# Expert layer of a graph and mixture-of-experts model: a loop over triples of 384 tokens with every product in fp32r parts, an inverse table for the gathers, and gelu evaluated twice

**Profiler page.** The page is one execution under the profiler, slowest core; times in us unless marked ns, Lnnn a source line. Parts: engine busy times, 40 slices in busy tenths (PEclk is TensorE's granted clock), DMA queues, the critical chain, the costliest instruction groups (busy, mean ns, idle before and its releaser), DMA issues. The chain is left out here.

```text
span 1254.5 us, 15894 instructions
## 1 busy us (share of the span) xinstructions
PE 1053.5 (84%) x5373; PEld 755.6 (60%) x5373; DVE 578.5 (46%) x1472; ACT 269.2 (21%) x582; POOL 171.6 (14%) x155
## 2 busy tenths in 40 slices
PE   1799999999999505999999999717899989899828
PEld 0355558744444205989988989613577866666526
DVE  4887760135443502554535545365441034845554
ACT  0232230111000103432332333102201122312230
POOL 0000103000000073340412415142000000000000
PEclk9799999999999757999999999958999997989959
DMA  8500012000000355163145145254001000000012
GB/s 273 214 1 1 1 61 93 2 1 0 1 0 1 142 140 185 52 235 124 55 162 185 49 169 187 69 152 150 1 2 34 1 1 1 1 1 2 1 43 82
DMA packets 41311, 90.11 MB, mean 72 GB/s; under 512 B 10379, under 2 KB 11460, under 8 KB 41246
## 3 DMA queue, kind: packets, MB, share of 16 engines
q1 hardware_dynamic: 23970, 49.64, 11.3%
q0 software_dynamic: 15968, 37.05, 9.1%
q10 hardware_dynamic: 1308, 2.56, 0.8%
HBM read 65.79 MB, written 23.41 MB: 71 GB/s over the span
## 5 line engine op out<-in xcount | busy, mean ns | idle before, releaser
L1036 PEld LDWEIGHTS bank<-slot_c,w_sb 128*128 128x128 f32 x1536 | 177.3, 194 | 3.0 <-DVE slot_c L1075 1.2
L1036 PE MATMUL bank<-slot_c,w_sb 128*128 128x128 f32 x1536 | 177.6, 277 | 0.8 <-DVE slot_c L1075 0.8
L1066 ACT ACTIVATE hid<-bank,b_sb 128x128 f32<-128x128 f32 x192 | 70.5, 367 | 203.1 <-PE bank L1036 202.9
L980 POOL TENSOR_TENSOR w_lo<-w_sb,w_hi 128x512 fp32r<-128x512 f32 x64 | 79.9, 1280 | 217.5 <-ACT w_hi L1054 217.5
L1085 DVE CAST hid_hi<-hid 128x128 fp32r<-128x128 f32 x192 | 62.3, 325 | 54.6 <-ACT hid L1066 54.6
L1045 PE MATMUL bank<-w_hi,hid_hi 128*128 128x512 f32 x192 | 77.2, 402 | 0.0
L1045 PE MATMUL bank<-w_lo,hid_hi 128*128 128x512 f32 x192 | 75.1, 391 | 0.0
L1045 PE MATMUL bank<-w_hi,hid_lo 128*128 128x512 f32 x192 | 74.8, 389 | 0.0
L242 PE MATMUL bank<-w_kv,xn_c 128*125 128x512 f32 x160 | 73.0, 599 | 0.0
L1323 PE MATMUL bank<-xn_c,qi 128*128 128x250 f32 x320 | 69.4, 380 | 2.8 <-PEq L1228 2.8
L1323 PEld LDWEIGHTS bank<-xn_c,qi 128*128 128x128 f32 x320 | 61.6, 193 | 10.7 <-issue 3.2
(11 more groups left out here) (302 smaller groups left out, 1791.3 us busy)
## 6 DMA issues: line engine op xcount, KB each, us to landing
w_sb<-in_L_ffn_w POOLq DMA_DIRECT2D x12, 2048.0 KB, 11.1
w_sb<-in_L_ffn_w SPq DMA_DIRECT2D x4, 2048.0 KB, 10.4
slots_x<-zeros SPq DMA_DIRECT2D x14, 512.0 KB, 5.6
slot_r<-slots_x SPq DMA_DIRECT2D x25, 256.0 KB, 2.8
slots_y<-y_sb SPq DMA_DIRECT2D x24, 256.0 KB, 2.0
out_x<-x_res SPq DMA_DIRECT2D x10, 250.0 KB
x_res<-in_x ACTq DMA_DIRECT2D x2, 1120.0 KB
w_kv<-in_L_mix_w_qkv SPq DMA_DIRECT2D x1, 2048.0 KB, 8.3
```

Of the source, the lines that this page charges most:

```text
L980: nc.gpsimd.tensor_tensor(w2_lo[:, e % 2, f], w2_sb[:, e % 2, f], w2_hi[:, e % 2, f].bitcast(F32), ALU.subtract).then_inc(s_wlo, 1)
L1036: ins = nc.tensor.matmul(hid_p[:, f % 4], w1_sb[:, q, b, f * P:(f + 1) * P], slot_c[:, b], start=b == 0, stop=b == KB - 1)
L1066: nc.scalar.activation(hid[:, f], hid_p[:, f % 4], ACT.Gelu, bias=b1_sb[:, q, f:f + 1]).then_inc(s_gelu, 1)
```

**Starting point.**

| what | value |
|---|---|
| time, median of 3 runs (lowest to highest) | 1261.58 us (1259.54 to 1265.62) |
| the profiled execution: time, span | 1256.42 us, 1254.5 us |
| TensorE, VectorE, ScalarE, GpSimd busy in the span | 84%, 46%, 21%, 14% |
| TensorE busy in 501 to 808 us, granted clock | 301.25 of 307 us, 1.00 |
| granted clock in 448 to 478 us, where TensorE does nothing | 0.50 |
| hidden products (L1036), busy | 177.6 us |
| gelu of 128 columns (L1066), one | 367 ns |
| cast of 512 columns of w2 on ScalarE (L1054), one | 617 ns |
| load of 2048 KB of weights, issue to landing | 11.1 us |
| last second product starts, its eviction ends | 806.37 us, 807.58 us |

**Task.**

```python
scores = softmax(xf @ gate_w + gate_b)
top_w, top_i = top_k(scores, 2)
top_w = top_w / top_w.sum(axis=-1, keepdims=True)
combine = zeros((T, 8)).at[arange(T)[:, None], top_i].add(top_w)
for e in range(8):
    h = gelu(xf @ w1[e] + b1[e], approximate=False)      # 512 -> 1024
    out = out + combine[:, e:e + 1] * (h @ w2[e] + b2[e])  # 1024 -> 512
```

**Patch.** The slots of 128 become triples of 384 tokens of one expert, and the loop runs over triples instead of over experts and slots; each triple loads and splits its own w1 and w2. The rows are no longer scattered ahead of the loop: they are stored in order (rows_d) by plain transfers in the stage before, 20 one-hot products on TensorE invert the table of places, and GpSimd gathers the rows of each triple by it. The hidden product is no longer fp32 but three fp32r products of 384 columns. ScalarE evaluates gelu twice on the same bank, once rounded to the fp32r high part and once in fp32, and VectorE subtracts. The results are scattered to rows in order of token and choice, and layer 1 reads them with plain loads. The zero fill of the slot tables is gone. The core of the diff:

```diff
-SLOTS = (2 * N - E0) // SLOT + E0 + 1
-SLOTS_SURE = 2 * N // SLOT + 1
+PARTS = 3
+TRI = PARTS * SLOT
+TRIPLES = (2 * N - 1) // TRI + E0
+SUBS = PARTS * (TRIPLES + 1)
...
+            hid_p = bank[:, 0:2, 0:TRI]
+            y_p = bank[:, 2:4, :]
+            turn_p = bank[:, 4:8, 0:TRI]
+            W1_ORDER = [(h, b) for h in range(2) for b in range(KB)]
+            BY_POOL, BY_DVE = (0, 1, 2, 4, 5, 6), (3, 7)
...
+            def load_w1(sp, source):
+                for j in range(4):
+                    h, k = j // 2, 2 * (j % 2)
+                    sp.dma_start(w1_in[:, k:k + 2, h * D:(h + 1) * D], source[:, k:k + 2, h * D:(h + 1) * D]).then_inc(s_w1in[h], 16)
+            def w1_piece(tensor, h, b):
+                return tensor[:, b, h * D:(h + 1) * D]
+            def w1_high(act, n):
+                for h, b in W1_ORDER:
+                    if b == 0:
+                        act.wait_ge(s_w1in[h], 32 * n)
+                    nc.scalar.copy(w1_piece(w1_hi, h, b), w1_piece(w1_in, h, b)).then_inc(s_w1hi, 1)
+            def w1_low(eng, engine, h, b, done, n):
+                eng.wait_ge(s_w1hi, 8 * n - 8 + 4 * h + b + 1)
+                engine.tensor_tensor(w1_piece(w1_lo, h, b), w1_piece(w1_in, h, b), w1_piece(w1_hi, h, b).bitcast(F32),
+                                     ALU.subtract).then_inc(done, 1)
+            def gather(pool, part):
+                pool.indirect_dma_start(out=slot_r[:, part], out_offset=None, in_=rows_d,
+                                        in_offset=bass.IndirectOffsetOnAxis(ap=gather_now[:, part:part + 1], axis=0)
+                                        ).then_inc(s_xl, 16)
...
+                        for n in range(2 * NT):
+                            pe.wait_ge(s_spot, n // NT + 1)
+                            ins = nc.tensor.matmul(bank[:, 3, 0:SUBS], hot_spot[:, n], hot_part[:, n],
+                                                   start=n == 0, stop=n == 2 * NT - 1)
+                        ins.then_inc(s_inv_t, 1)
...
+                        chain(V.tensor_tensor(hot_part[:], smallc[0:TP, 192:192 + SUBS].unsqueeze(1).to_broadcast(wide),
+                                              part_no[:].rearrange("p c t -> p (c t)").unsqueeze(2).to_broadcast(wide), ALU.is_equal))
+                        V.tensor_tensor(hot_part[:], hot_part[:], smallc[0:TP, 168:168 + 2 * NT].unsqueeze(2).to_broadcast(wide),
+                                        ALU.mult).then_inc(s_part, 1)
+                        for c in range(2):
+                            V.tensor_tensor(hot_spot[:, c * NT:(c + 1) * NT],
+                                            smallc[0:TP, 256:256 + P].unsqueeze(1).to_broadcast([TP, NT, P]),
+                                            spot[:, c].unsqueeze(2).to_broadcast([TP, NT, P]), ALU.is_equal).then_inc(s_spot, 1)
...
+                        dve.wait_ge(s_inv_t, 1)
+                        chain(V.tensor_scalar(token[:], bank[:, 3, 0:SUBS], ROUND, None, ALU.add))
+                        chain(V.tensor_scalar(token[:], token[:], ROUND, 1.0, ALU.subtract, ALU.subtract))
+                        chain(V.tensor_scalar(wrap[:], token[:], float(N), -float(N), ALU.is_ge, ALU.mult))
+                        V.scalar_tensor_tensor(gather_i[:], token[:], 0.0, wrap[:], ALU.max, ALU.add).then_inc(s_ids, 1)
...
-                        pool.wait_ge(s_pl, 1)
-                        for i in range(NT):
-                            for c in range(2):
-                                pool.indirect_dma_start(
-                                    out=slots_x, out_offset=bass.IndirectOffsetOnAxis(ap=place_i[:, c, i:i + 1], axis=0),
...
+                        pool.wait_ge(s_ids, 1)
+                        nc.gpsimd.tensor_copy(gather_now[:], gather_i[:, 0:PARTS]).then_inc(s_now, 1)
+                        pool.wait_ge(s_now, 1)
+                        pool.wait_ge(s_rows, 64)
+                        for part in range(PARTS):
+                            gather(pool, part)
...
+                    total = read_total(sp)
+                    with sp.Fori(0, total) as g:
+                        g = nc.s_assert_within(g, 0, TRIPLES - 1, skip_runtime_bounds_check_because="the table holds the number of triples")
+                        e = expert_of(sp, g)
+                        w2 = t["L0_ffn_w2"][bass.ds(e, 1)].rearrange("a (b p) n -> p (a b) n", p=P)
+                        sp.wait_ge(s_yd, g * PARTS + 1)
+                        for j in range(4):
+                            sp.dma_start(w2_in[:, 2 * j:2 * j + 2], w2[:, 2 * j:2 * j + 2]).then_inc(s_w2in[j // 2], 16)
+                        sp.wait_ge(s_ye, g * PARTS + 1)
+                        sp.dma_start(b2_sb[:], t["L0_ffn_b2"][bass.ds(e, 1)].rearrange("a n -> (a n)").partition_broadcast(P)).then_inc(s_b2, 16)
+                        e = expert_of(sp, g + 1)
+                        sp.wait_ge(s_hd, g * FB + FB)
+                        load_w1(sp, t["L0_ffn_w1"][bass.ds(e, 1)].rearrange("a (b p) n -> p (a b) n", p=P))
+                        sp.wait_ge(s_gelu, g * FB + FB + 2)
+                        sp.dma_start(b1_sb[:], t["L0_ffn_b1"][bass.ds(e, 1)].rearrange("a p n -> (a p) n")).then_inc(s_b1, 16)
...
+                    total = read_total(pool)
+                    pool.wait_ge(s_ids, 2)
+                    with pool.Fori(0, total) as g:
+                        g = nc.s_assert_within(g, 0, TRIPLES - 1, skip_runtime_bounds_check_because="the table holds the number of triples")
+                        pool.wait_ge(s_xl, g * (16 * PARTS) + 16 * PARTS)
+                        pool.wait_ge(s_xt, g * KB + KB)
+                        nc.gpsimd.tensor_copy(gather_now[:], gather_i[:, bass.ds(g * PARTS + PARTS, PARTS)]).then_inc(s_now, 1)
+                        pool.wait_ge(s_now, g * 2 + 2)
+                        pool.sem_inc(s_passed, 1)
+                        for part in range(PARTS):
+                            gather(pool, part)
+                        for f in BY_POOL:
+                            pool.wait_ge(s_w2hi, g * FB + f + 1)
+                            nc.gpsimd.tensor_tensor(w2_lo[:, f], w2_in[:, f], w2_hi[:, f].bitcast(F32),
+                                                    ALU.subtract).then_inc(s_w2lo_pool, 1)
+                        for h in range(2):
+                            for b in (0, 2):
+                                w1_low(pool, nc.gpsimd, h, b, s_w1lo_pool, g + 2)
+                        nc.gpsimd.tensor_copy(scatter_now[:], scatter_i[:, bass.ds(g * PARTS, PARTS)]).then_inc(s_now, 1)
+                        pool.wait_ge(s_now, g * 2 + 3)
+                        pool.sem_inc(s_passed, 1)
+                        for part in range(PARTS):
+                            pool.wait_ge(s_ye, g * PARTS + part + 2)
+                            pool.sem_inc(s_passed, 1)
+                            pool.indirect_dma_start(
+                                out=rows_y, out_offset=bass.IndirectOffsetOnAxis(ap=scatter_now[:, part:part + 1], axis=0),
+                                in_=y_sb[:, part], in_offset=None).then_inc(s_ys, 16)
+                        pool.wait_ge(s_ys, g * (16 * PARTS) + 16 * PARTS)
+                        pool.sem_inc(s_sc, 1)
...
+                    def turn(n):
+                        pe.wait_ge(s_xl, n * (16 * PARTS))
+                        for b in range(KB):
+                            for part in range(PARTS):
+                                ins = nc.tensor.transpose(turn_p[:, b, part * P:(part + 1) * P], slot_r[:, part, b * P:(b + 1) * P], ident[:])
+                            ins.then_inc(s_xt, 1)
+                    pe.sem_inc(s_yd, 1)
+                    turn(1)
+                    total = read_total(pe)
+                    with pe.Fori(0, total) as g:
+                        pe.wait_ge(s_xlo, g * KB + KB)
+                        for f in range(FB):
+                            if f % 4 == 0:
+                                pe.wait_ge(s_w1lo_pool, g * 4 + 2 + f // 2)
+                                pe.wait_ge(s_w1lo_dve, g * 4 + 2 + f // 2)
+                            pe.wait_ge(s_gelu, g * FB + f + 1)
+                            for b in range(KB):
+                                for k, (left, right) in enumerate(((w1_hi, x_hi), (w1_hi, x_lo), (w1_lo, x_hi))):
+                                    ins = nc.tensor.matmul(hid_p[:, f % 2], left[:, b, f * P:(f + 1) * P], right[:, b],
+                                                           start=b == 0 and k == 0, stop=b == KB - 1 and k == 2)
+                            ins.then_inc(s_hd, 1)
+                        turn(g + 2)
+                        for part in range(PARTS):
+                            if part != 1:
+                                pe.wait_ge(s_ye, g * PARTS + 1 + part // 2)
                              for f in range(FB):
...
+                                if part == 0:
+                                    pe.wait_ge(s_hlo, g * FB + f + 3)
```

(128 more changed lines are left out.)

237 lines of the change are left out of this document (65 added, 172 removed).

**After the run.** The edit cost 3.4% of the run time.

| | before | after |
|---|---|---|
| median (lowest to highest) | 1261.40 us (1259.54 to 1265.62) | 1305.18 us (1301.36 to 1305.49) |
| span of the profiled execution | 1254.5 us | 1299.5 us |

The changed kernel is slower: the ratio of after to before is 1.0335, with a 95% interval of 1.0303 to 1.0367.

What follows compares the result with a forecast made beforehand. TensorE was taken to set the time in the expert stage. The terms were -17 (gate), +45 (loop) and -3 (result loads), together +25 on 1261.6 us: 1287 us, between 1264 and 1307.

Steps and rivals of the forecast that it cites:

- forecast sign: Whole kernel: slower, +25 us from 1261.6, with chances of 0.84 slower, 0.07 the same and 0.09 faster.
- main cause: Expert loop: experts with five and four slots need more triples, so 24 slots become 10 triples, 30 parts.
- the loop: Expert stage: ten triples and 3 us for the cold start take 368 us against 322.7 before, 45 more.
- the way back to layer 1: After the expert loop: plain loads of the results instead of gathers save about 3 us.
- The gate stage: Ahead of the expert loop: the first hidden product comes at about 467 us instead of 484.2, 17 us earlier.
- The length of a triple's own work: TensorE in one triple: 16.3 us hidden products, 16.4 second products, 1.8 transposes, 34.5 us in all.
- The waits in a triple: Expert loop: 2 us per triple, for ScalarE's gelus and casts outlasting TensorE's 2.04 us block and the late gather.

**Why the forecast sign held, and which steps of it missed.**

The forecast was 1287 us, between 1264 and 1307, and slower; the change took 1305.18 us instead of 1261.40. Sign and main cause were right, and two terms of the sum were sized too low: the loop by 8.4 us and the way back to layer 1 by 11.6. Both err to the same side, so the time lies 18 us above the forecast and only 2 below the end of its range.

**The main cause: padding.** A triple costs 37 us whether its 384 rows are full or not, and the real routing gives one expert five slots of 128 and another four, so that ten triples do the work of 24 slots. This was shown directly: with a routing that gives every expert about 312 rows, the changed kernel runs eight triples and takes 1225.28 us, 36.5 us less than the kernel before on the same routing (1261.81). The two extra triples cost 72.6 us in the loop (376.8 instead of 304.2). Without them the change would have been a gain.

**The gate stage: right in the sum, with luck in its parts.** The forecast set the first hidden product at 467 us, 17 us earlier than before; it came at 467.01. Twenty scatters of about 1.5 us each and their landing are replaced by 8.7 us of small products and three gathers. The forecast gave 10 us to the one-hot work with the small products, 11 to the gathers and 5 to turning and splitting. Counted from 440.69 us, where the kernel before knew its places, they took 13.8, 8.2 and 4.3: the first was too low by nearly what the others were too high.

**The length of a triple's own work: right in the sum.** The forecast gave 34.5 us: 16.3 for the hidden products at 0.17 us each, 16.4 for the second products, 1.8 for the turn. Undisturbed phases measured 16.67, 16.43 and about 1.28 us, 34.4 in all; here too 0.4 too little meets 0.5 too much.

**The waits in a triple: too low, and only one of the two named is there.** The forecast added 2 us for each triple, because two gelus and two casts on ScalarE outlast TensorE's block, and because the gather comes only after the last scatter has landed. Measured are 3.0: of the loop's 376.8 us, 344 are own work, 2.4 the cold start and 0.7 the last eviction (VectorE taking the last result out of PSUM). The gather was late, by up to 1.5 us and 6.1 us in all. But TensorE never waited for ScalarE in the loop: ScalarE's two gelus and two casts follow each other in 2.08 us (551.04 to 553.12), and the 12 products of a block take 12 x 0.1736 = 2.08. What was missed is VectorE against GpSimd. A VectorE subtraction of two SBUF tensors, 0.56 us alone, took as much as 8.49 us while GpSimd ran six subtractions in a row, and the second products waited behind it, 22 us over ten triples. With those six moved to VectorE the longest such subtraction took 0.59 us, every second product phase took 16.4 to 16.6 us, and the kernel 1281.71 us, 23.5 less. With one gelu instead of two, and the rounding on VectorE, it took 1330.12 us, 25 more: that is work for the engine that is held up. The loop measured 376.8 us where the forecast had 368; the old loop is 323.4, not 322.7, as 806.9 is where its last eviction starts and not where it ends. The Trainium skill, SBUF — State Buffer, section "SBUF: two separate sides", says that VectorE with two SBUF inputs and a GpSimd instruction that reads SBUF exclude each other for a whole instruction, and that the one that starts first goes ahead. The trace agrees that such a VectorE instruction stands still, and differs in the rest: in one triple it stood for six GpSimd instructions, 7.46 us, not for one of 1.25, and it had started 0.60 us ahead of the first of them (556.29 and 556.89).

**Back to layer 1: wrong sign.** The forecast said that plain loads of the results save 3 us against gathers; this stretch became 8.6 us longer (98.0 instead of 89.4 from the last eviction to the first neighbour product). What it left out is the way by which the results leave the loop. The last of them now go by an indirect scatter from GpSimd instead of a plain store from SyncE, and layer 1 begins 8.9 us after the last eviction's end (843.76 to 852.69) instead of 2.7 (807.58 to 810.25), 6.3 us more. The transfer is the smaller part of it, as the scatter landed 2.7 us after its issue and the store 2.0. Behind the scatter stands GpSimd's DRAIN at the end of the block, 4.96 us long from 847.50, and layer 1 begins 0.2 us after its end; in the kernel before it was over at 786.8 us, 20 us ahead of the last eviction. What this DRAIN waits for the traces do not show, and no run leaves it out.

The other 2.4 us stay open. From the start of layer 1 to the first neighbour product the change took 89.1 us and the kernel before 86.7, but three variants of the change with the same code there took 86.0 (even routing), 87.4 (low parts of w2 on VectorE) and 87.0 (one gelu), and the kernel before with the even routing 87.8. So the 3 us that the loads were to save do not show either. With the loads of layer 1's attention weights held back until the results are nearly all used it was 85.3 us, with the biases loaded ahead of the second half of the results 88.6; neither is clear enough of this spread to be called a cause.

The loop's +53.4, the gate's -17.2 and this +8.6 make +44.8 us, and the spans differ by 45.0.

**What to carry to other kernels.**

Before tiles of routed work are made larger, count from the trace how many each group will need: here a triple was 5% cheaper than three slots (37.3 us instead of 39.2), and the change lost because two groups of eight spilled into a second one. When work is shared between VectorE and GpSimd in the same phase, look for single VectorE instructions that are many times their usual length; here one that reads two SBUF tensors paid for running beside a row of GpSimd ones. And look at what a block ends on: here the last store moved from SyncE to GpSimd, GpSimd's DRAIN of 5 us came onto the path with it, and a faster load behind it has to win that back first.

**What was not expected of the hardware.**

A VectorE instruction with two SBUF inputs stood for a whole row of six GpSimd ones (8.48 us against their 7.46), while GpSimd ran at its usual 1.25 us each. Elsewhere the two took turns: with all of w2 on VectorE, its next contact with GpSimd is the w1 part, where both are slowed. VectorE's line, then GpSimd's:

```profile
558.34 3.07 DVE L853 TENSOR_TENSOR w_lo<-w_in,w_hi 128x512 fp32r<-128x512 f32 x2 [2.51 <-ACT w_hi L849]
```

```profile
557.87 6.41 POOL L853 TENSOR_TENSOR w_lo<-w_in,w_hi 128x512 fp32r<-128x512 f32 x4 [8.20 <-ACT w_hi L849]
```

VectorE's two took 3.07 us instead of 1.28, GpSimd's four 6.41 us, 1.60 each. What decides between standing aside and taking turns is left open, but in the trace of the change the order of the starts goes with it. The nine VectorE instructions that stood for a whole row (7.91 to 8.49 us) all began 0.01 to 0.60 us ahead of the row's first subtraction, and the 39 with two SBUF inputs that began while a GpSimd subtraction ran took 0.93 to 1.78 us. To begin ahead is not enough, though: seven others did so and took their usual 0.54 to 0.56 us. No run varies the order alone. VectorE's instructions that read one operand from PSUM were not touched: four subtractions for x_lo took 1.94 us beside GpSimd's w1 part (at 530.08 in the trace of the change) and 1.95 us without it (at 553.88 with all of w2 on VectorE). One SBUF input is not always safe, though: with one gelu, a cast from SBUF to SBUF took 1.46 us beside GpSimd instead of 0.36.
